# Narrow setup matmuls placed between wide ones in a fused attention and expert kernel

## The edit

The same matmuls are issued in another order. `pair_weights`, `queries`, `global_keys` and `scores` are unchanged.

- The narrow matmuls of the global keys and of pairs 0 to 3 stand ahead of the first quarter's queries of pairs 4 to 7, those of pairs 4 to 7 each behind the queries of the same pair.
- Of the 16 groups of scores of the global queries, the first 12 stand ahead of the two `global_keys` groups, the last four behind them.
- The first queries of code quarter 1 (the second of four) are issued ahead of `xpv` instead of at the start of step 0, and take their turn in the banks before it.

```diff
@@ work_turns
     for k in range(2):
         turn(("egc", 0, k))
+    turn(("q", *queries_at(0)))
     turn(("xpv",))
     for i in range(NSTEP):
...
-        if queries_at(i) is not None:
+        if i > 0 and queries_at(i) is not None:
             turn(("q", *queries_at(i)))
@@ tensor_program
         scores(0, 4)
-        for p in range(4, 8):
-            if p % 2 == 0:
-                e.wait_ge(s_wq[p // 2], 16)
-            queries(0, p)
+        def of_globals(p):
+            for ci in range(NC):
+                m = e.matmul(pv_b[0][:, 8 + 4 * p:12 + 4 * p], pair_weights(p, ci),
+                             XGC[:, 64 * ci:64 * ci + 4], start=(ci == 0), stop=(ci == NC - 1))
+            return m
 
         e.wait_ge(s_gs, 4)
         for kc in range(2):
...
-        for p in range(8):
-            for ci in range(NC):
-                i = e.matmul(pv_b[0][:, 8 + 4 * p:12 + 4 * p], pair_weights(p, ci),
-                             XGC[:, 64 * ci:64 * ci + 4], start=(ci == 0), stop=(ci == NC - 1))
+        for p in range(4):
+            of_globals(p)
+        for p in range(4, 8):
+            if p % 2 == 0:
+                e.wait_ge(s_wq[p // 2], 16)
+            queries(0, p)
+            i = of_globals(p)
         pg.tick(i)
...
+        e.wait_ge(s_k, 6)
+        for t in range(12):
+            scores_of_globals(t)
         for k in range(2):
             global_keys(0, k)
         e.wait_ge(s_k, 8)
-        for t in range(NT):
...
+        for t in range(12, NT):
+            i = scores_of_globals(t)
         i.then_inc(s_exf, 1)
         scores(1, 0)
         scores(1, 1)
+        queries(*queries_at(0))
         for t in (14, 15):
...
-            if queries_at(i) is not None:
+            if i > 0 and queries_at(i) is not None:
                 queries(*queries_at(i))
```

More of the change, by code:

```diff
@@ L897, in tensor_program, with scores_of_globals @@
         e.wait_ge(s_vgz, 1)
+        def scores_of_globals(t):
+            for kc in range(2):
+                for s in range(2):
+                    m = e.matmul(ex_p[:, 512 * s + 32 * t + 16 * kc:512 * s + 32 * t + 16 * (kc + 1)],
+                                 KB[64 * s:64 * (s + 1), 2048 * kc + 128 * t:2048 * kc + 128 * (t + 1)],
+                                 QKG[64 * s:64 * (s + 1), 8 + 16 * kc:24 + 16 * kc], start=True, stop=True)
+            return m
+        e.wait_ge(s_k, 6)
+        for t in range(12):
+            scores_of_globals(t)
         for k in range(2):
```

## The computation

```python
# b=8 sequences, l=2048 tokens, d=1024; 16 heads of 64, 4 key/value groups, 4 global positions
q = _rope((x @ Wq + bq) ...); k = _rope((x @ Wk + bk) ...); v = (x @ Wv + bv) ...
win = jnp.abs(idx[:, None] - idx[None, :]) <= 256
mask = win | isg[:, None] | isg[None, :]          # isg: the 4 global positions
probs = softmax(q @ k.T / 8 + where(mask, 0, -inf))
x = _layernorm(x + (probs @ v) @ Wo + bo)
# 8 experts, the best 2 of each token, weighted by a softmax of their two logits
x = _layernorm(x + sum_over_2(w * (x @ expert_w[e].T)))
```

## The kernel as it stood

| what | value |
|---|---|
| median time | 528.11 us (528.1 to 528.67) |
| profiled execution, its own time | 528.26 us |
| its span on the slowest core (core 4) | 526.5 us |
| spans of cores 0 to 7 | 526.2, 523.1, 523.5, 526.4, 526.5, 524.8, 524.8, 523.1 us |
| TensorE busy, core 4 | 463.9 us (88%) |
| TensorE share of the chain that ended last | 76% |
| mean granted clock, cores 0 to 7 | 0.952, 0.955, 0.955, 0.952, 0.951, 0.955, 0.954, 0.957 |
| granted clock on core 4, 59 to 61 us | 0.50 |
| granted clock on core 1, 54.7 to 76 us | 1.00 |
| VectorE idle before step 1's first division and query work, steady steps | 1.59 and 0.46 us |

### Profiler output for the unedited kernel

The page is one execution under the profiler, slowest core; times in us unless marked ns, Lnnn a source line. Parts: engine busy times, 40 slices in busy tenths (PEclk is TensorE's granted clock), DMA queues, the critical chain, the costliest instruction groups (busy, mean ns, idle before and its releaser), DMA issues.

```text
span 526.5 us, 11289 instructions; the slowest of 8 cores (523.1 to 526.5 us)
## 1 busy us (share of the span) xinstructions
PE 463.9 (88%) x4333; PEld 244.7 (46%) x4333; DVE 324.2 (62%) x667; ACT 282.7 (54%) x396; POOL 276.2 (52%) x298
## 2 busy tenths in 40 slices
PE   0999989999999999999999995459999999999930
PEld 0756744444445445444444453425555555555510
DVE  8487766665766676667654578721211766766784
ACT  0134249998676777667789844002222354454463
POOL 8203017668687777776788890042224545544330
PEclk9999899999999999999999998559999999999985
DMA  8999923999989797629977189958457699989773
GB/s 146 175 191 193 180 98 33 110 112 109 135 124 140 120 160 128 140 37 133 206 127 165 61 266 330 299 173 270 123 144 216 193 262 279 270 258 280 218 244 120
DMA packets 27051, 91.69 MB, mean 174 GB/s; under 512 B 3376, under 2 KB 3764, under 8 KB 26104
## 3 DMA queue, kind: packets, MB, share of 16 engines
q0 software_dynamic: 12304, 44.87, 51.3%
q1 hardware_dynamic: 12968, 39.81, 23.6%
q10 hardware_dynamic: 1728, 6.29, 3.7%
HBM read 94.38 MB, written 35.39 MB: 246 GB/s over the span
## 4 chain that ended last, share of the span: by engine, by line
PE 76%; ACT 9%; DVE 6%; DMA 6%; POOL 1%; issue 1%; POOLq 0%
PE mp L1053 26%; PE wb L736 18%; ACT ES L1074 8%; PE sp L772 7%; PE pv L786 5%; PE pv L789 4%; DMA XB<-xfm 3%; PE mp_t L1036 3%; PE mp L959 3%; PE wb L743 2%; PE wb L699 2%; PE wt L832 1%; DMA ys<-YB 1%; PE mp_g L1025 1%; DMA YP<-ys,RI 1%
## 5 line engine op out<-in xcount | busy, mean ns | idle before, releaser
L618 POOL TENSOR_TENSOR ES<-ES,CB 128x256 bf16<-128x256 bf16 (+1 forms) x160 | 140.3, 888 | 110.0 <-ACT ES L1074 109.1
L1074 ACT ACTIVATE ES<-sp 128x1024 bf16<-128x1024 f32 (+2 forms) x160 | 145.9, 954 | 46.0 <-PE sp L772 45.4
L1053 PE MATMUL mp<-EW,XGT 128*128 x624 | 143.2, 384 | 0.0
L1184 ACT CAST YB<-mp 128x1024 bf16<-128x1024 f32 x39 | 39.5, 1012 | 111.9 <-PE mp L1053 107.4
L1053 PEld LDWEIGHTS mp<-EW,XGT 128*128 128x128 bf16 x624 | 60.1, 99 | 66.6 <-issue 3.4
L645 POOL DMA_INDIRECT XG<-x1s,RI x39 | 37.1, 952 | 85.4 <-PE mp_t L1036 51.3
L1672 DVE COPY XGT<-mp_t 128x1024 bf16<-128x1024 bf16 x39 | 27.0, 692 | 78.7 <-PE mp_t L1036 78.0
L786 PE MATMUL pv<-ES,VB 128*64 128x512 bf16 (+2 forms) x448 | 64.6, 314 | 0.0
L789 PE MATMUL pv<-ES,CB 128*64 128x512 bf16 (+2 forms) x448 | 61.8, 307 | 0.0
L772 PE MATMUL sp<-QP,KB 64*128 64x512 bf16 (+2 forms) x448 | 53.7, 310 | 3.1 <-ACT ES L1074 2.7
L736 PE MATMUL wb<-XB,WQ 128*64 128x512 bf16 x384 | 45.7, 380 | 0.0
(11 more groups left out here) (198 smaller groups left out, 622.2 us busy)
## 6 DMA issues: line engine op xcount, KB each, us to landing
ewb<-ewt POOLq DMA_DIRECT2D x6, 2048.0 KB, 25.6
EW<-ewb SPq DMA_DIRECT2D x6, 2048.0 KB, 18.8
ys<-YB SPq DMA_DIRECT2D x39, 256.0 KB
XR<-xstd SPq DMA_DIRECT2D x16, 512.0 KB, 9.3
out<-ZA ACTq DMA_DIRECT2D x12, 512.0 KB, 4.5
XB<-xfm POOLq DMA_DIRECT2D x8, 512.0 KB, 22.7
x1s<-AT SPq DMA_DIRECT2D x16, 256.0 KB, 11.4
EW<-ewt POOLq DMA_DIRECT2D x2, 2048.0 KB, 20.2
```

Of the source, the lines that this page charges most:

```text
L618: e.tensor_tensor(v, v, m, ALU.mult).then_inc(s_mask, 1)
L1053: i = e.matmul(mp[a % 2][:, 512 * half:512 * (half + 1)], XGT[a % 2][:, 128 * ci:128 * (ci + 1)], EW[:, DynSlice(v + (1024 * ci + 512 * ha ...
L1074: e.activation(dst, src, AF.Exp, scale=0.125).then_inc(s_sr[n % 2], 1)
L1184: e.copy(YB[a % 2][:], mp[a % 2][:]).then_inc(s_yr, 1)
```

## Forecast, written ahead of the run

TensorE and what it waits for were taken to bound the kernel; moving matmuls into waits was to save 0.8 + 0.6 + 1.2 = 2.6 us, giving 525.5 us, 80% range 524.0 to 527.3 us.

## Timing with the edit

The edit hardly moved the run time (+0.31%).

The changed kernel took 530.11 us (median of 6 runs) against 528.11 us; the ratio of its runs to those of before is 1.0031, 95% interval 1.0017 to 1.0045. The median is over all six runs; the ratio leaves out one of them, at 562.36 us, in which the mean granted clock of one die's cores was only 0.86 to 0.91. The change made the kernel some 1.6 us slower, where 2.6 us less were forecast.

What follows compares the result with a forecast made beforehand.

Steps and rivals of the forecast that it cites:

- The 0.6 us from the queries: Wait of 1.56 us before the product with the exponentials: filled with step 0's queries; 0.6 us kept, as VectorE divides late.
- The 0.8 us from filling the first wait: TensorE's 0.83 us wait before the queries of pairs 4 to 7: narrow matmuls fill it, everything behind comes 0.8 us sooner.
- The 1.2 us from the clock: Keys of quarter 3 behind the narrow block: no clock fall once it is broken up; 1.7 us on slow cores, 1.2 counted.
- The way to end slower that the prediction named: Moved narrow matmuls between wide ones take about 98 ns, not 25 ns: 5.8 us added, 531.3 us; chance of slower 0.06.

## Afterwards

### Why the prediction was wrong

**The main cause: a bank, not a matmul.** The prediction let step 1's queries start as soon as TensorE came to them: its sum had no term for the bank that they write. It counted 0.6 us of gain from putting the queries of step 0 into the wait ahead of the product with the exponentials. But the change also put them ahead of that product in the list that hands out the two PSUM banks. So step 1's queries got the bank of step 0's queries, which VectorE frees last, instead of that of the product. They waited 2.00 us for it (profile of the changed kernel). With the banks alone handed out as before, and every matmul in the changed order, the kernel took 527.33 us, 0.28% less than before, instead of 0.31% more. With the queries alone moved and the banks swapped it took 530.79 us, 0.37% more than before; with the narrow matmuls alone moved 528.75 us, no difference. The wait is one on a semaphore, and the rule for it is in the Trainium skill, "PSUM — Partial Sum Buffer", section "PSUM bank collisions raise a hardware error": a bank is to be guarded by semaphores so that no two engines use it at once. The trace agrees: VectorE's last operation on the bank ends at 80.01 us, TensorE's first matmul into it starts at 80.06 us.

**The 0.6 us from the queries: right in size, once the banks are right.** With the banks as before, the queries ahead of the product and the block of narrow matmuls in its old place, the distance from the keys of quarter 2 to the queries of step 2 was 44.02 us on a core at full clock, against 44.62 us before: 0.60 us. The reason given, that VectorE divides late, is what bounds it: with only the banks put back TensorE waits 0.75 us for this division. That gain takes in both moves that the forecast had priced together, the queries of step 0 and 48 of the 64 score matmuls.

**The 0.8 us from filling the first wait: not there.** The prediction put narrow matmuls into a wait of 0.83 us and took it that everything behind would come 0.8 us sooner. TensorE did get ahead (on core 1 the keys of quarter 3 began 18.09 us after those of quarter 2, against 18.97 us), and VectorE took it away. Each of the four wide groups of queries now ends later, since a narrow group stands ahead of all of them and one between each two. VectorE processes the four, then the global rows, then the last keys, so it is later by the same amount. How much room it had depends on the core. The trace of core 4 before shows an idle time of 2.13 us ahead of the last keys, but there the clock of TensorE had fallen. On core 1 before, at full clock, VectorE's rows were:

```profile
60.24 1.41 DVE L1397 TENSOR_TENSOR VGZ<-pv,CF 32x256 bf16<-32x256 f32 x4
62.09 0.01 DVE L1264 LOAD_MASK_SELECT RS<-RS  x1 [0.45 <-ACT RS L1104]
```

and TensorE's row behind them:

```profile
64.29 1.92 PE L712 MATMUL wb<-WV,XB 128*128 128x256 bf16 x16 [0.26 <-DVE VB L1308]
```

On core 1 of the changed kernel the three were:

```profile
60.54 1.41 DVE L1410 TENSOR_TENSOR VGZ<-pv,CF 32x256 bf16<-32x256 f32 x4
61.88 0.00 DVE L1277 LOAD_MASK_SELECT RS<-RS  x1
64.07 1.92 PE L713 MATMUL wb<-WV,XB 128*128 128x256 bf16 x16 [1.52 <-DVE VB L1321]
```

VectorE had room of 0.45 us before, and none is left. The delay was twice that room: VectorE's work on the values of the global rows began 20.67 us behind the keys of quarter 2 before (60.24 - 39.57), and 21.57 us behind them in the changed kernel (60.54 - 38.97). So VectorE became the last to be ready and TensorE's wait ahead of the second half of the last values grew from 0.26 us to 1.52 us. With the narrow matmuls alone moved, the distance shrank by 0.07 us, not 0.8 us. With the banks right, putting the 80 narrow matmuls back into their block made the distance 0.37 us shorter: VectorE's room of 0.45 us was there again, and TensorE's wait was 0.27 us.

**The 1.2 us from the clock: the fall left one place and came back at another.** Behind the block of narrow matmuls the clock was at the lower of its levels (granted 0.50, the 1.2 GHz level) on cores 3 and 4 before: their 32 matmuls took 5.25 and 5.33 us, those of the others 3.67 us. (The third slow core, 0, had its fall elsewhere, behind the wait of 1.56 us: the product with the exponentials took 1.67 us instead of 1.07 us and the queries of step 0 behind it 2.93 us instead of 1.92 us; the prediction put all three down to the block.) In the changed kernel all eight cores took 3.67 us there, as forecast. But in the new wait of 2.00 us the clock fell on three of the eight: step 1's queries took 3.23, 2.98 and 2.90 us on cores 3, 5 and 6, and 1.92 us on the others. The forecast had set 0.5 us aside for a return of this kind; it was a wait made by the change itself that brought it back, and nothing of the 1.2 us was left. With the banks handed out as before, and all else as in the changed kernel, the granted clock was full on all eight cores of the profiled execution from 38 to 95 us.

**The way to end slower that the prediction named did not happen.** It feared that narrow matmuls between wide ones would take 98 ns each. They keep their own pace: ScalarE's reads of the wide groups were 1.73 us apart before (49.77 and 51.50 us on core 4) and are 1.92 us apart with eight narrow matmuls between them (51.34 and 53.26 us on core 3). That is about 25 ns for each narrow one, as in the block (64 in 1.74 us, the last one's tail included), not 98 ns. The Trainium skill, "TensorE: Matmul & The Clock Gate", section "Wait — 56ns, not 53.3ns?", has starts never closer than about 25 ns however narrow the matmul. For the matmuls of 4 columns over all 128 rows both traces agree; the scores of the global queries, which use 64 rows each, came at 15 ns (64 in 0.96 us), and there the measurement decides.

**What the sum comes to.** From before to the changed kernel the mean span of the eight profiled cores rose by 0.85 us: 0.88 us is the loss by order, and falls of the clock of full length hit three cores in each kernel. With only the banks put back, the mean span over all cores of the seven executions behind its ratio was 524.41 us, against 526.18 us for the five of the changed kernel, 1.77 us less. Order gives 1.11 us of that. The falls behind the new wait of 2.00 us gave another 1.4 to 1.6 us on each of three cores (step 2's queries 46.90, 47.14 and 47.09 us behind the keys of quarter 2, against 45.50 us), 0.58 us in the mean of eight, if the profiled execution stands for the others. That is 1.69 us. In the time, which the slowest core sets, a fall counts in full: 1.11 us and one fall are 2.5 to 2.8 us, and the medians, 530.11 and 527.33 us, differ by 2.8 us. The ratios to the kernel before differ by 0.59%, which is 3.1 us; the two kernels were measured on two occasions, each beside the kernel before (528.11 and 528.70 us), and the 0.3 us between 2.8 and 3.1 us stays open.

### What to carry to other kernels

Where groups take turns in a few buffers, moving one group moves the buffer of every neighbour in the list: write down for each group who had its buffer last and when that reader is done, before and after. The order of issue and the order of turns are separate choices; here keeping the turns and changing only the order of issue made a loss of 0.31% into a gain of 0.28%. And read the room that another engine has on a core at full clock: where TensorE's clock had fallen, VectorE looked idle for 2.13 us, and at full clock it had 0.45 us.

### What the runs showed of the hardware that was not expected

The clock of TensorE falls on some cores and not on others, with the same program and the same waits. Behind the block of 80 narrow matmuls, which has no idle time in it, it fell on 5 of 24 cores (two before, one with the queries alone moved, two with the block put back), each time with the 32 matmuls behind it at 5.23 to 5.33 us instead of 3.67 us. With the narrow matmuls spread it fell there on none of 24. Ahead of step 1's queries TensorE waited 2.00 us on 12 cores (eight in the changed kernel, four with the queries alone moved), and behind this wait the clock fell on 6 of them; on the four cores that waited 0.67 to 1.61 us there, and on the 32 that did not wait, the same queries took 1.92 us. Behind the wait of 1.56 to 1.76 us ahead of the product with the exponentials it fell on 2 of 16 cores (one before, one with the narrow matmuls alone moved), and on none of the 32 of the kernels in which that wait was filled. The time is set by the slowest of eight cores, so a fall that can hit any core is paid for often: in each of the five executions behind the changed kernel's ratio some core had a span of at least 527.1 us, and in the seven with the banks put back none was above 525.9 us. The Trainium skill, "TensorE: Matmul & The Clock Gate", section "What's actually happening", calls the effect variable from run to run, with the same kernel being slow for a different number of matmuls. No kernel here was profiled twice; what these traces add is that the effect also varies between the cores of one execution.
